# Turned context split at the front of the slot, last scores through ACT and GpSimd, and routing and two expert blocks ahead of the last head sums

**Trace summary.** One profiled execution on the slowest core, in us unless ns is written; L12 is line 12 of the kernel. 1 busy time (PEld: TensorE's weight loads), 2 busy tenths in 40 slices (PEclk: granted clock), 3 DMA queues, 4 the chain that ended last, 5 costly groups with the idle time before them and its releaser, 6 DMA issues.

```text
span 530.1 us, 11303 instructions
## 1 busy us (share of the span) xinstructions
PE 499.0 (94%) x3457; PEld 399.6 (75%) x3457; DVE 388.4 (73%) x936; ACT 331.7 (63%) x614; POOL 322.2 (61%) x327
## 2 busy tenths in 40 slices
PE   7969999999999999999999999888899999999995
PEld 4656887787778778868877886776688787788884
DVE  5589587696696696786876966865888776775754
ACT  3658467476575575584674768654667766766553
POOL 4546455555644745654655558405888778778884
PEclk9999999999999999999999999899999999999999
DMA  8141101001011011011010030005225243243251
GB/s 267 34 148 42 40 1 41 21 20 40 0 39 40 0 40 40 0 40 35 4 40 19 10 127 1 1 4 159 74 90 160 64 140 123 81 159 107 81 175 40
DMA packets 21006, 33.74 MB, mean 64 GB/s; under 512 B 3892, under 2 KB 8052, under 8 KB 20852
## 3 DMA queue, kind: packets, MB, share of 16 engines
q1 hardware_dynamic: 20080, 31.84, 19.2%
q10 hardware_dynamic: 900, 1.58, 0.9%
HBM read 31.04 MB, written 2.36 MB: 63 GB/s over the span
## 4 chain that ended last, share of the span: by engine, by line
PE 30%; POOL 23%; issue 20%; DVE 14%; ACT 6%; DMA 3%; SPq 1%; POOLq 1%; DVEq 1%; ACTq 0%
POOL keys L467 9%; PE bank L504 7%; PE bank L506 6%; PE bank L505 6%; PE bank L571 4%; PE bank L553 4%; DVE r_lo L1073 3%; POOL probs L399 3%; POOL pt_lo L472 2%; POOL probs L407 2%; PE bank L561 2%; DVE pt_lo L1073 2%; POOL c_lo L368 2%; DMA keys<-routes 2%; POOL c_hi L364 1%
## 5 line engine op out<-in xcount | busy, mean ns | idle before, releaser
L1073 DVE TENSOR_TENSOR r_lo<-bank,r_hi 128x512 fp32r<-128x512 f32 x128 | 79.4, 682 | 59.7 <-ACT r_hi L853 59.7
L467 POOL TENSOR_TENSOR keys<-keys 128x512 f32<-128x512 f32 x64 | 88.3, 1386 | 38.4 <-DVE keys L1372 25.5
L399 POOL TENSOR_TENSOR probs<-probs,row_max 128x512 f32<-128x512 f32 x46 | 48.2, 1048 | 71.3 <-DVE row_max L1154 71.3
L853 ACT ACTIVATE keys<-bank 128x512 f32<-128x512 f32 x128 | 72.9, 594 | 23.7 <-PE bank L506 20.5
L407 POOL TENSOR_TENSOR probs<-probs,inv 128x512 f32<-128x512 f32 x47 | 49.0, 1057 | 62.0 <-DVE inv L1164 62.0
L504 PE MATMUL bank<-ct_hi,m_hi 128*128 128x256 f32 x256 | 75.2, 294 | 8.8 <-POOL ct_lo L377 7.7
L504 PE MATMUL bank<-r_hi,b_hi 128*128 128x256 f32 x256 | 73.4, 287 | 2.6 <-DVE r_lo L1073 2.6
L506 PE MATMUL bank<-r_lo,b_hi 128*128 128x256 f32 x256 | 73.0, 285 | 0.0
L505 PE MATMUL bank<-r_hi,b_lo 128*128 128x256 f32 x256 | 73.0, 285 | 0.0
L505 PE MATMUL bank<-ct_hi,m_lo 128*128 128x256 f32 x256 | 72.3, 282 | 0.0
L506 PE MATMUL bank<-ct_lo,m_hi 128*128 128x256 f32 x256 | 72.2, 282 | 0.0
(11 more groups left out here) (156 smaller groups left out, 1210.7 us busy)
## 6 DMA issues: line engine op xcount, KB each, us to landing
keys<-routes SPq DMA_DIRECT2D x128, 128.0 KB, 2.9
craw<-in_ctx SPq DMA_DIRECT2D x32, 128.0 KB, 2.7
ctr<-in_ctx_t SPq DMA_DIRECT2D x16, 128.0 KB, 2.2
xt<-in_x_t SPq DMA_DIRECT2D x16, 128.0 KB, 2.2
out_x<-craw SPq DMA_DIRECT2D x8, 256.0 KB, 2.9
xall<-in_x SPq DMA_DIRECT2D x1, 1536.0 KB, 6.9
keys<-in_w_gate SPq DMA_DIRECT2D x1, 576.0 KB, 3.4
keys<-in_wq SPq DMA_DIRECT2D x2, 256.0 KB, 3.9
```

What stands on the lines that cost most here:

```text
L399: nc.gpsimd.tensor_tensor(part, part, row_max[:, heads].unsqueeze(2).to_broadcast(list(part.shape)), ALU.subtract).then_inc(shifted, 1)
L467: nc.gpsimd.tensor_tensor(at, at, ring[:, n, :], ALU.mult).then_inc(scaled, 1)
L853: copy = lambda dst, src: nc.scalar.activation(dst, src, ACT.Copy)
L1073: sub = lambda dst, a, b: nc.vector.tensor_tensor(dst, a, b, ALU.subtract)
```

**Timings so far.**

- time, median of 3 runs: 530.52 us (530.51 to 532.9)
- profiled execution, its own time: 531.84 us
- its span: 530.1 us
- mean granted TensorE clock: 0.996
- busy: PE / DVE / ACT / POOL: 499.0 / 388.4 / 331.7 / 322.2 us
- share of the span: 94% / 73% / 63% / 61%

**Computes.**

```python
x = x + attention(layernorm(x), ctx, ctx)          # 16 heads, causal softmax, out @ Wo.T + bo
# then, with x = layernorm(x):
shared = silu(x @ ws_gate) * (x @ ws_up) @ ws_down
scores = sigmoid(x @ gate_w.T)
topk_w, topk_idx = top_k(scores, 2)
topk_w = topk_w / (topk_w.sum(-1, keepdims=True) + 1e-20) * 2.5
route = zeros((T, E)).at[arange(T)[:, None], topk_idx].set(topk_w)
g = einsum('th,ehm->etm', x, w_gate)
u = einsum('th,ehm->etm', x, w_up)
eo = einsum('etm,emh->eth', silu(g) * u, w_down)
x_out = x_residual + einsum('te,eth->th', route, eo) + shared
```

**Patch.** On GpSimd the split of the turned context (`split_ctx_t`) moves from behind `shift` and `normalise` to ahead of them, in every lower slot but the first and the last body's. In the last group ACT copies the scores out of PSUM, DVE only takes their maxima, and GpSimd shifts them; it was DVE that did both from PSUM. GpSimd's splits of the expert weights are interleaved with that. The routing of the first quad (DVE, TensorE, ACT and its store) moves ahead of residues of the last group, and TensorE computes expert blocks 0 and 1 of the first quad ahead of the last head sums. PSUM banks of the last group are dealt out anew.

```diff
--- before.py
+++ after.py
@@ -58,7 +58,7 @@
         key_bank = [bank[2], bank[6], bank[2], bank[3], bank[4], bank[2], bank[6], bank[5]]
         pv_bank = [bank[0:2], bank[3:5], bank[0:2], bank[3:5]]
         last_turned = [bank[2], bank[5]]
-        last_pv_bank = [[bank[0], bank[2]], bank[3:5], [bank[1], bank[5]], bank[3:5]]
+        last_pv_bank = [bank[4:6], [bank[0], bank[2]], [bank[1], bank[3]], bank[4:6]]
         score_bank = bank[5:7]
         acc = bank[7]
         first_key_bank = [bank[4], bank[7], bank[0], bank[1]]
@@ -422,11 +422,14 @@
                     group = 2 * i + parity
                     if last and s == 1:
                         split_ctx(group + 1, 1 - parity, i + parity)
+                    turn_early = r == 0 and not (first and s == 0)
+                    if turn_early and not last:
+                        split_ctx_t(group + 2, parity, i + 1)
                     shift(group + r, 1 - r)
                     normalise(group + r, 1 - r)
                     if last:
                         continue
-                    if r == 0:
+                    if r == 0 and not turn_early:
                         split_ctx_t(group + 2, parity, i + 1)
                     if s == 2:
                         deviations(i + 1)
@@ -436,12 +439,14 @@
                         split_ctx(group + 1, 1 - parity, i + parity)
 
             def last_group():
-                for k in range(4):
-                    weight_low(k)
+                weight_low(0)
+                weight_low(1)
+                shift(GROUPS - 1, 1)
+                weight_low(2)
+                normalise(GROUPS - 1, 1, (0,))
+                nc.gpsimd.memset(route_fill, 0.0).then_inc(route_filled, 1)
+                weight_low(3)
                 x2_low_first()
-                pool.wait_ge(scores_done, 3 * GROUPS)
-                nc.gpsimd.memset(route_fill, 0.0).then_inc(route_filled, 1)
-                normalise(GROUPS - 1, 1, (0,))
 
             def weight_low(k):
                 hi, lo, raw = ffn_parts[k]
@@ -481,7 +486,7 @@
                         deviation2(GROUPS - 4 + 2 * (2 - last_groups) + n - 6)
 
             def fill_unused_rows():
-                pool.wait_ge(probs_made, nth(GROUPS - 1, 1, 0))
+                pool.wait_ge(x2_lo_made, 1)
                 for k, rows in enumerate(wd_fill):
                     nc.gpsimd.memset(rows, 0.0).then_inc(wd_filled, 1)
                     pool.wait_ge(wd_filled, k + 1)
@@ -713,13 +718,12 @@
                     at_least(pe, attn_copied, group - 1)
                     at_least(pe, x2_made, group - 1)
                     add_heads(range(HEADS))
-                if last:
-                    turn_x2(0, bank[2], xn2_first)
-
                 pe.wait_ge(pt_lo_made, 4 * group + 4)
                 pe.wait_ge(ctx_lo_made, group + 1)
                 probs_by_ctx(parity, 0)
                 probs_by_ctx(parity, 1)
+                if last:
+                    turn_x2(0, bank[2], xn2_first)
 
             def last_group():
 
@@ -752,12 +756,13 @@
                 pe.wait_ge(ctx_lo_made, group + 1)
                 for b in range(3):
                     probs_by_ctx(1, b, last_pv_bank)
-                pe.wait_ge(logit_made, 1)
                 pe.wait_ge(x2_made, group - 1)
+                turn_route(0, bank[6])
+                turn_attn(group - 1, acc[:, GT:2 * GT])
+                pe.wait_ge(r_lo_made, 8 * group + 2)
+                probs_by_ctx(1, 3, last_pv_bank)
+                pe.wait_ge(route_copied, 1)
                 turn_x2(1, x2_bank, xn2)
-                turn_attn(group - 1, acc[:, GT:2 * GT])
-                pe.wait_ge(r_lo_made, 8 * group + 4)
-                probs_by_ctx(1, 3, last_pv_bank)
 
             def body(i, first):
                 for parity in range(2):
@@ -810,16 +815,15 @@
 
             def quad_body(quad, odd, ahead, first=False, second=False):
                 for n in range(BLOCKS):
+                    if first and n < 2:
+                        pe.wait_ge(r_lo_made, 8 * GROUPS - (4, 2)[n])
                     gate_up(quad, odd, n, ahead > 0)
-                    if first and n == 0:
+                    if first and n == 1:
                         pe.wait_ge(r_lo_made, 8 * GROUPS)
                         pe.wait_ge(attn_copied, GROUPS - 1)
                         pe.wait_ge(x2_made, GROUPS - 1)
-                        add_heads(range(HEADS // 2))
-                        turn_route(0, route_bank)
-                        add_heads(range(HEADS // 2, HEADS))
-                    if first and n == 1:
-                        pe.wait_ge(x2_made, GROUPS - 1)
+                        add_heads(range(HEADS))
+                    if first and n == 2:
                         turn_attn(GROUPS - 1, acc[:, GT:2 * GT])
                     if n >= LAG:
                         down(quad, odd, n - LAG, first)
@@ -872,10 +876,17 @@
                 copy(keys[:, parity, 2 * j:2 * j + 2, :].rearrange("p h t -> p (h t)"), src[:]
                      ).then_inc(keys_copied, 1)
 
-            def exponentials(group, r, body_no, at, half, late=False):
+            def scores_out(group, half):
+                act.wait_ge(scores_done, nth(group, 1, half))
+                if half == 0:
+                    act.wait_ge(pt_done, 4 * group)
+                part, _ = probs_part(1, half)
+                copy(part, score_bank[half][:].rearrange("p (h k) -> p h k", k=SEQ)).then_inc(masked, 1)
+
+            def exponentials(group, r, body_no, at, half):
                 if half == 0:
                     act.wait_ge(rstd1_made, body_no + 1)
-                act.wait_ge(masked if late else shifted, nth(group, r, half))
+                act.wait_ge(shifted, nth(group, r, half))
                 part, _ = probs_part(r, half)
                 nc.scalar.activation(part, part, ACT.Exp, scale=rstd1[:, at, :]).then_inc(exp_made, 1)
 
@@ -963,35 +974,47 @@
                         weight_high(k)
                 if not (first and parity == 0):
                     attn_out(group - 1)
+                r_high(group, 0)
+                r_high(group, 1)
                 if last:
                     act.wait_ge(x2t_done, 1)
                     copy(x2_f, bank[2][:]).then_inc(x2_f_made, 1)
-                r_high(group, 0)
-                r_high(group, 1)
 
             def last_group():
                 group = GROUPS - 1
+                scores_out(group, 0)
+                scores_out(group, 1)
+                r_high(group - 1, 2)
+                exponentials(group, 1, BODIES - 1, 3, 0)
+                r_high(group - 1, 3)
+                exponentials(group, 1, BODIES - 1, 3, 1)
+                probs_t_high(group, 1, 0, 0, last_turned)
+                probs_t_high(group, 1, 0, 1, last_turned)
                 act.wait_ge(x2_f_made, 1)
                 copy(x2_hi[:, 0, :], x2_f).then_inc(x2_hi_made, 1)
-                exponentials(group, 1, BODIES - 1, 3, 0, True)
-                r_high(group - 1, 2)
-                exponentials(group, 1, BODIES - 1, 3, 1, True)
-                r_high(group - 1, 3)
-                probs_t_high(group, 1, 0, 0, last_turned)
-                probs_t_high(group, 1, 0, 1, last_turned)
+                logit_silus(0, None)
+                probs_t_high(group, 1, 1, 0)
+                probs_t_high(group, 1, 1, 1)
                 act.wait_ge(pt_done, 4 * group + 2)
                 layer_norm2(1, xn2)
-                probs_t_high(group, 1, 1, 0)
-                probs_t_high(group, 1, 1, 1)
-                logit_silus(0, None)
                 attn_out(group - 1)
-                for b in range(4):
-                    r_high(group, b, last_pv_bank)
+                r_high(group, 0, last_pv_bank)
+                r_high(group, 1, last_pv_bank)
+                route_out(0, bank[6])
+                r_high(group, 2, last_pv_bank)
+                r_high(group, 3, last_pv_bank)
 
             def body(i, first):
                 for parity in range(2):
                     lower_slot(i, parity, first)
                     upper_slot(i, parity, first, False)
+
+            def route_out(quad, src):
+                act.wait_ge(route_turned, quad + 1)
+                at_least(act, route_stored, 16 * quad)
+                copy(route_t, src[0:EXPERTS, :]).then_inc(route_copied, 1)
+                act.wait_ge(route_copied, quad + 1)
+                act.dma_start(routes[bass.ds(quad, 1)].rearrange("q e t -> (q e) t"), route_t).then_inc(route_stored, 16)
 
             def logit_silus(quad, home):
                 act.wait_ge(logit_made, quad + 1)
@@ -1006,13 +1029,6 @@
 
 
             gate_bank = bank[0:2]
-
-            def route_out(quad):
-                act.wait_ge(route_turned, quad + 1)
-                at_least(act, route_stored, 16 * quad)
-                copy(route_t, route_bank[0:EXPERTS, :]).then_inc(route_copied, 1)
-                act.wait_ge(route_copied, quad + 1)
```

(32 more changed lines are left out.)

**Outcome.** Faster: a run takes 2.8% less time than it did.

The changed kernel takes 516.2 us (median of 4 runs, 515.45 to 516.3) against 530.65 us before (530.51 to 532.9): 14.45 us less, ratio 0.9715, 95% interval [0.9687, 0.9742]. The profiled execution took 515.45 us, with a span of 513.7 us and a mean granted clock of 1.0.

A forecast was written before the change was run, and what follows sets the result against it. TensorE was taken to set the pace in the attention loop. The terms gave 530.5 - 7.0 - 1.2 - 4.5 = 517.8 us; the forecast was 517.5 us, range 513.5 to 522.5.

The forecast's parts named there:

- The largest term of the sum: Attention loop: thirteen of fourteen TensorE waits for the low part of the turned context go, 13 x 0.54 = 7.0 us.
- two smaller terms: Residues of the previous group in the last group, 1.2 us, and the start of the expert part, 4.5 us.
- the split has room before the shift: GpSimd in the attention loop: the split fits into 3.87 us idle before the shift, which is not delayed.
- The strongest way to a slower kernel: Attention loop: late split delays every shift by over 0.54 us, TensorE's clock falls; about 534 us; slower given 0.03.
- The residues of the previous group: Last group: TensorE waits 1.65 us for them; with two DVE subtractions gone they come about 1.2 us earlier.
- The start of the expert part: TensorE idles 4.2 us in two windows plus about 1 us of smaller gaps; 4.5 us expected back.
- The first scale on GpSimd: Expert part: with the routing ahead of the residues it starts some 8 us earlier.
- Both steps named: Start of the expert part: routing ahead of the residues, and two expert blocks covering the residues; together within the 4.5 us.
- The clock: TensorE after the last group's 1.65 us wait: clock drops (0.89); whether it still would was left open, nothing counted.

**Why the prediction was right, and where its sum was not.**

The forecast was 517.5 us in a range of 513.5 to 522.5 us, and the kernel takes 516.2 us. The direction and the total held, and so did the mechanism of the largest part. The largest term of the sum was too small, one cost was missed, two smaller terms were too large, and for one of these the reason given makes up only half. These errors ran against each other, so that the total came within 1.5 us is partly luck. The sum itself gave 517.8 us; for the 0.3 us between it and the forecast no reason was stated.

**The main cause: GpSimd's split of the turned context no longer holds up TensorE in the attention loop.** TensorE sets the pace there, and once per group it waited for the low part of the context. With the split alone put ahead of the shift, the loop body went from 41.28 to 39.68 us, and the kernel from 530.51 to 520.54 us in the executions at a mean clock of 0.999. Thirteen waits gone are 10.4 us; 0.94 us of it came back in the first body, so the move is worth 9.45 us of the 14.45 us.

**The step that was mis-sized: what one wait costs.** The prediction counted 7.0 us, the matmuls' idle time of 0.54 us in 13 waits. It measured 0.80 us each, 10.4 us. The rows of before show why. The waits of TensorE's weight loads for the split in the kernel before (us in all, times, longest), and then the matmuls around one such wait:

```profile
PEld bank L504 <- POOL ct_lo L377: 11.0, 14, 1.0
```

```profile
298.81 1.09 PE L561 MATMUL bank<-ident,probs 128*128 128x128 f32 x8
300.40 0.39 PE L504 MATMUL bank<-ct_hi,m_hi 128*128 128x256 f32 x1 [0.50 <-POOL ct_lo L377]
300.62 0.28 PE L505 MATMUL bank<-ct_hi,m_lo 128*128 128x256 f32 x1
300.74 0.28 PE L506 MATMUL bank<-ct_lo,m_hi 128*128 128x256 f32 x1
```

and the same place after the change:

```profile
289.36 1.09 PE L566 MATMUL bank<-ident,probs 128*128 128x128 f32 x8
290.21 0.37 PE L509 MATMUL bank<-ct_hi,m_hi 128*128 128x256 f32 x1
```

A matmul of 256 columns is drawn 0.28 us long but the next one starts 0.12 us after it: in a stream the records overlap, and what the last matmul shows behind the start of its successor is lost only when there is no successor. From the first transpose to the first key projection it was 300.40 - 298.81 = 1.59 us and is 290.21 - 289.36 = 0.85 us: 0.74 us for a wait that shows 0.50 us of idle time. The weight loads showed it too: they stood idle 0.74 us at this place, and 11.0 us in 14 waits or 0.79 us each. But they price a wait only where the matmul behind them waits as well. Ahead of the transposes the weight loads stand idle for over 24 us in each kernel, the matmuls for 0.5 us, and the change took none of it away. Kernel before, then the changed one:

```profile
PEld bank L561 <- DVE r_lo L1073: 13.9, 17, 1.1
PEld bank L561 <- POOL probs L407: 10.6, 13, 0.8
```

```profile
PEld bank L566 <- DVE r_lo L1088: 13.9, 17, 1.1
PEld bank L566 <- POOL probs L407: 10.7, 14, 0.8
```

The Trainium skill, Perfetto Trace Analysis, section Identifying the Most-Contended Engine, says that the busy share of matmuls is not a good measure of how close a kernel is to its roofline, because they are pipelined, and names the share of the peak rate and the busy share of the weight loads in its place; for a single wait, the rows above show the matmuls' idle time too small by a third. The Trainium skill, TensorE: Matmul & The Clock Gate, section Step-by-step: what each phase is for, has the drain of one matmul overlap the fill of the next in a stream; the trace agrees, with 0.12 us from start to start at a drawn length of 0.28 us.

**The cost that was missed.** The prediction said that the split has room before the shift, from an idle time of 3.87 us in one slot of the last body. That holds in the steady slots (3.85 to 3.94 us were idle there, some 1.7 us still are after the change, and the shift is not late), but not in the second slot that the change touches, in the first body, where only 0.23 us were idle. There the shift came about 1.1 us late, and through the exponentials and key copies behind it TensorE's scores, with a wait of 1.09 instead of 0.15 us: 0.94 us. With the split left late in that body alone that wait went away, the wait for the split came back, and the kernel took 515.87 us against 516.2 us; by the traces the trade is 0.18 us. The strongest way to a slower kernel that the prediction named, a split that holds up every shift, thus did occur, in one slot of thirteen.

**The residues of the previous group: 1.2 us forecast, 0.86 us measured.** TensorE's wait for them fell from 1.65 to 0.83 us. The reason given, DVE's two subtractions leaving its queue, makes up half: with them put back the stretch from the head sums before was 0.41 us longer. The other 0.45 us were not in the reason. They go with the turning of the first quad, which moved behind two context products on TensorE, with its copy behind their high parts on ACT, so that ACT starts the high parts of the residues 0.45 us earlier; that order was not put back alone, so these 0.45 us are read from the traces and not shown by a run.

**The start of the expert part: 4.5 us forecast, 3.85 us measured.** This is by the trace of the kernel with the early split alone, whose clock did not drop in this stretch: from the head sums to the turning of the third quad it took 366.39 - 327.36 = 39.03 us, and 361.19 - 326.01 = 35.18 us with the whole change. The forecast took most of TensorE's idle time here, 4.2 us in two windows and about 1 us of smaller gaps. But 1.81 us of that is a wait for the third quad's layer norm, which the change does not touch and which is 1.82 us after it. The waits that went were, in the kernel with the early split alone, 0.97, 0.41, 0.87, 0.65 and 0.21 us, 3.11 us in all, and gave 3.85 us. The first scale on GpSimd came 8.1 us earlier behind the head sums, as forecast (342.19 - 326.01 = 16.18 us after 351.60 - 327.36 = 24.24 us with the early split alone). Both steps named were needed. With the routing back behind the residues the kernel took 519.82 us, 3.3 us or more above the changed one; with the head sums back between the first two expert blocks it took 517.6 us, 1.4 us above, which is one wait of 1.46 us. By the traces the two losses are 3.77 and 1.29 us. So of this gain the early routing alone keeps 3.85 - 1.29 = 2.6 us, and the two blocks ahead alone keep 0.1 us: the order of the blocks pays only where the routing is early.

**The clock: nothing counted, and that was half right.** In the profiled execution of the kernel before, the clock was 0.89 in the stretch around that 1.65 us wait; the matmuls there went from a spacing of 0.12 to one of 0.21 us for about 4 us, which cost 1.3 us. In the kernel with the early split alone the same wait of 1.65 us passed at a clock of 1.00. So the drop is no fixed price of the wait. Nor is that wait needed for a low clock: with the split late in the first body and all else changed, where the wait is 0.83 us in the trace, one execution ran at 0.993 and took 517.42 us. Over runs of the kernel before, the mean clock went from 1.0 (529.93 us) by 0.997 (531.07 us) to 0.987 (534.33 us). The changed kernel ran at 0.999 or 1.0 in all four. By the schedule alone the gain is 9.45 + 0.86 + 3.85 = 14.2 us; the other 0.3 us of the 14.45 us are small beside these differences of clock and those of the start, and were not taken apart further.

**The sum.** Forecast 7.0 + 1.2 + 4.5 = 12.7 us; measured 10.4 - 0.94 + 0.86 + 3.85 = 14.2 us. The total came out close because the loop's gain was taken 3.4 us too small, and the missed cost and the two generous terms took back about 1.9 us of that.

**What to carry to other kernels.**

The price of a TensorE wait is best taken from start to start of the matmuls around it, against a place where the wait is absent. The idle time of the matmuls leaves out the drain and fill, here a third of the cost, and that is multiplied by the trips of a loop. That third is no constant: five waits of 3.11 us in all gave 3.85 us, and one wait of 1.46 us cost 1.29 us. The weight loads' idle time is a second reading, but only where the matmuls wait too. Before idle time is counted as gain, ask of each wait whether the change touches what releases it; one of 1.81 us stayed. Work moved into another engine's idle time must be held against that idle time in every slot it enters, the first trip too, since one of thirteen slots had no room. Where two reorderings feed the same wait chain, undo each alone: here the early routing kept 2.6 of 3.85 us without the covered head sums, and the covered head sums 0.1 us without the early routing.

**What the runs showed of the hardware.**

- The clock of TensorE is not a fixed function of the program. With the same kernel, mean granted clocks of 1.0 and 0.987 went with 529.93 and 534.33 us. Behind a wait of 1.65 us, with TensorE busy 14.96 of the 17.00 us that end with it, the clock fell to the lower level (1.2 GHz, a spacing of 0.21 instead of 0.12 us) for some 4 us in one execution, and behind the same wait it stayed at 2.4 GHz in another kernel's.
- The start differs from execution to execution. The seven kernels traced do the same work in their first 28 us, and TensorE reached the same transposes of the first body at 27.61 us in the changed kernel, at 28.36 us in the one before and between these in the other five. What set this was not traced: the first context split, which waits for a load, started at 8.25 us in the changed kernel and at 6.95 us in the one before, later in the kernel that was ahead. A difference of a few tenths of a microsecond has to be read between landmarks of a trace and not from two times.
